# First stage of a pre-norm block: half of x ahead of W, outputs by halves as W's tiles come, and another order of sums in w3

**Trace summary.** One profiled execution on the slowest core, in us unless ns is written; L12 is line 12 of the kernel. 1 busy time (PEld: TensorE's weight loads), 2 busy tenths in 40 slices (PEclk: granted clock), 3 DMA queues, 4 the chain that ended last, 5 costly groups with the idle time before them and its releaser, 6 DMA issues.

```text
span 2328.1 us, 28490 instructions; the slowest of 8 cores (2301.1 to 2328.1 us)
## 1 busy us (share of the span) xinstructions
PE 2252.3 (97%) x10051; PEld 1010.3 (43%) x10256; DVE 1142.1 (49%) x1112; ACT 501.9 (22%) x711; POOL 369.5 (16%) x484
## 2 busy tenths in 40 slices
PE   5999999999999999999989999999999999999999
PEld 2434344444444444444434444444444444444444
DVE  7767896333334533333655679433333533333374
ACT  4445442111111111111102554111111111111100
POOL 0024452001000010000102456000010000100000
PEclk9888999999999999999999999999999999999999
DMA  7734554655658556565996445445454664544584
GB/s 237 151 85 63 105 86 79 110 93 99 105 86 172 92 98 106 87 111 88 193 186 123 78 82 93 88 87 117 82 106 99 145 122 82 110 95 92 110 200 123
DMA packets 87692, 259.94 MB, mean 112 GB/s; under 512 B 10497, under 2 KB 25857, under 8 KB 86274
## 3 DMA queue, kind: packets, MB, share of 16 engines
q0 software_dynamic: 50688, 184.57, 46.2%
q1 hardware_dynamic: 36002, 73.42, 10.8%
q10 hardware_dynamic: 864, 0.10, 0.0%
HBM read 408.00 MB, written 34.60 MB: 190 GB/s over the span
## 4 chain that ended last, share of the span: by engine, by line
PE 85%; DMA 5%; DVE 4%; issue 3%; SPq 1%; ACT 1%; POOL 1%; DVEq 0%; another core or an unknown queue 0%; ACTq 0%; POOLq 0%
PE ps L686 69%; PE ps L644 12%; PE ps L601 2%; DMA sl<-sp 1%; DMA sp<-tmp 1%; DMA sl<-xT 1%; DVE sums L803 1%; DMA tmp<-x1d 1%; DMA raw<-w3w 1%; SPq L415 1%; PE ps L579 1%; PE ps L581 1%; DVE sl L844 0%; DMA outT<-sl 0%; DVE sums L787 0%
## 5 line engine op out<-in xcount | busy, mean ns | idle before, releaser
L686 PE MATMUL ps<-sl,raw 128*128 128x512 bf16 x4515 | 1020.2, 381 | 19.8 <-POOL sl L551 6.5
L686 PE MATMUL ps<-sl,sums 128*128 128x512 bf16 x3387 | 765.9, 379 | 6.4 <-DVE sums L793 2.3
L686 PEld LDWEIGHTS ps<-sl,raw 128*128 128x128 bf16 x4608 | 451.6, 98 | 566.8 <-issue 28.5
L686 PEld LDWEIGHTS ps<-sl,sums 128*128 128x128 bf16 x3456 | 337.5, 98 | 411.5 <-issue 4.4
L644 PE MATMUL ps<-sl,raw 128*128 128x512 bf16 x1004 | 241.2, 391 | 11.0 <-DVE sl L844 5.4
L905 DVE TENSOR_TENSOR tmp<-ps,tmp 128x512 f32<-128x512 f32 x60 | 41.5, 692 | 379.5 <-PE ps L686 360.5
L644 PE MATMUL ps<-sl,sums 128*128 128x512 bf16 x753 | 182.7, 391 | 6.4 <-DVE sums L803 5.4
L507 POOL DMA_DIRECT2D raw<-h2w x128 | 67.5, 530 | 706.6 <-PE ps L686 682.7
L1218 ACT ACTIVATE sl<-ps,sh_sb 128x512 bf16<-128x512 f32 x64 | 44.0, 687 | 591.6 <-PE ps L686 562.4
L507 POOL DMA_DIRECT2D raw<-h1w x128 | 68.2, 535 | 620.7 <-PE ps L686 573.4
L644 PEld LDWEIGHTS ps<-sl,raw 128*128 128x128 bf16 x1024 | 100.7, 100 | 141.5 <-issue 47.4
(11 more groups left out here) (105 smaller groups left out, 1243.4 us busy)
## 6 DMA issues: line engine op xcount, KB each, us to landing
raw<-h1w POOLq DMA_DIRECT2D x128, 512.0 KB, 7.9
raw<-h2w POOLq DMA_DIRECT2D x128, 512.0 KB, 8.5
raw<-w POOLq DMA_DIRECT2D x64, 512.0 KB, 8.1
raw<-w3w POOLq DMA_DIRECT2D x32, 512.0 KB, 11.9
sp<-tmp SPq DMA_DIRECT2D x120, 128.0 KB, 9.5
x1d<-sl SPq DMA_DIRECT2D x16, 512.0 KB, 3.4
sl<-sp SPq DMA_DIRECT2D x8, 1024.0 KB, 8.9
sl<-sp SPq DMA_DIRECT2D x8, 896.0 KB, 11.7
```

What stands on the lines that cost most here:

```text
L686: m = e.matmul(one_bank(n, p), lhs(group_of(n), p)[:, k * P:(k + 1) * P], opnd(c, layer_of(i), RHS[p], k), start=(opens and k == 0), stop= ...
```

**Timings so far.**

| what | value |
|---|---|
| time, median of 3 runs | 2314.82 us (2314.78 to 2314.84) |
| profiled execution | 2329.64 us; slowest core's span 2328.1 us (cores: 2301.1 to 2328.1 us) |
| granted TensorE clock, mean of a core | 0.981 to 0.995; core 0: 1.00 up to 40 us, 0.81 to 0.83 from 40 to 200 us, 0.94 from 200 to 300 us |
| TensorE busy | 2252.3 us (97%) |
| VectorE / ScalarE / GpSimd busy | 1142.1 / 501.9 / 369.5 us |
| VectorE, residual of 128x1024: multiply, then add | 1224 and 1284 ns |
| VectorE, subtraction of 128x512 bf16, first stage | 420 ns |
| GpSimd, product of 128x512 bf16 (large layers) | 1605 ns |
| DMA in the first 20 us, 20 to 40, 40 to 60 | 247, 291, 173 GB/s |

**Computes.**

```python
def reference(x, W, bias, w1_w, w1_s, w2_w, w2_s, h1_w, h1_s, h2_w, h2_s, w3_w, w3_s):
    # x: (8, 2048, 1024); W: (1024, 1024); w1, w2: (4096, 1024); h1, h2: (4096, 4096); w3: (1024, 4096)
    h = layernorm(x) @ W.T + bias
    x = x + cumsum(h, axis=-1)                       # inside blocks of 1024, i.e. along one token's features
    n = layernorm(x)
    h = silu((n @ w1_w.T) * w1_s) * ((n @ w2_w.T) * w2_s)
    h = gelu((h @ h1_w.T) * h1_s)
    h = gelu((h @ h2_w.T) * h2_s)
    return x + (h @ w3_w.T) * w3_s                   # the ternary weights are -1, 0 or 1
```

**Patch.** SyncE loads the first half of chunk 0's x, then W, then the second half. VectorE casts the first half and only then scans W; GpSimd subtracts the first half's mean. TensorE goes through W's tiles as they come and adds each to all eight outputs of the first half ("HH", two outputs to a PSUM tensor), then takes the second half's column sums and its outputs in pairs. The residual of chunk 0 is made by halves, ScalarE casts the second half. In w3 the weight sums 1 and 2 of the next unit come after product 3's result, and the sums of chunk 1's x move from unit 49 to unit 51, in three parts; the load that they need moves behind the last residual load. Store counters are kept apart for even and odd units, and so the first unit of chunk 1 waits for the stores of even units only.

```diff
-    out = [("BIAS",), ("LN", 1, 0, 0), ("H0", 0), ("H0", 1), ("LN", 1, 0, 1), ("H0", 2)] + [("H", 0, o) for o in range(6)]
-    out += norm(1, 1) + [("H", 0, 6), ("H", 0, 7), ("H", 1, 0), ("H", 1, 1)] + norm(2, 0)
+    out = [("BIAS",), ("LN", 1, 0, 0)] + [("HH", 0, m) for m in range(4)] + [("LN", 1, 0, 1)]
+    out += [("HH", 1, m) for m in range(3)] + norm(1, 1) + [("HH", 1, 3), ("H", 1, 0), ("H", 1, 1)] + norm(2, 0)
...
-CHAINS = [k for k in tensor_order() if k[0] not in ("P", "H") or (k[0] == "H" and k[1:] not in ((0, 0), (0, 1), (0, 2)))
-          or (k[0] == "P" and opener(k[1], k[2]) == k[2])]
+CHAINS = [k for k in tensor_order() if k[0] != "P" or opener(k[1], k[2]) == k[2]]
 CHAIN_AT = {k: i for i, k in enumerate(CHAINS)}
-for _o in range(3):
-    CHAIN_AT["H", 0, _o] = CHAIN_AT["H0", _o]
...
-            for i in range(ND):
-                e.dma_start(out=w_raw(i), in_=wT[i * P:(i + 1) * P, :]).then_inc(s_wl[i], 16)
-            for h in range(2):
+            def load_half(h):
                 for i in range(ND):
                     e.dma_start(out=half(x_t(0, i), h), in_=xT[i * P:(i + 1) * P, h * HT:(h + 1) * HT]
                                 ).then_inc(s_x0l[h][i], 16)
+
+            load_half(0)
+            for i in range(ND):
+                e.dma_start(out=w_raw(i), in_=wT[i * P:(i + 1) * P, :]).then_inc(s_wl[i], 16)
+            load_half(1)
...
                         load_residual(0)
                         e.wait_ge(s_pe, PE_AT["P", n - 1, 4])
                         load_residual(1)
-                        if c == 0:
+                    elif j < 3:
+                        for b in range(4):
+                            e.wait_ge(s_out[(j - 1) % 2][b], 16 * (2 * c + 1))
+                        load_residual(j + 1)
+                        if c == 0 and j == 2:
                             e.wait_ge(s_xnst, 16)
                             e.dma_start(out=sl[PLACES[1, "h1"]["X"]][:, :], in_=xnd).then_inc(s_xnld, 16)
...
+            for i in range(ND):
+                e.wait_ge(a_mbf, ln_no(1, 0, 0))
+                e.tensor_tensor(half(xbf(0, i), 0), half(xbf(0, i), 0), half(mbf, 0), SUB).then_inc(g_xc, 1)
...
+            def attn_tile(h, o, i):
+
+                return e.matmul(half(bank(("HH", h, o // 2)), o % 2), w_cum(i)[:, o * P:(o + 1) * P], half(xbf(0, i), h),
+                                start=(i == 0), stop=(i == ND - 1), skip_group_check=True)
+
+            def attn_first():
+
+                for i in range(ND):
+                    e.wait_ge(v_wcum, i + 1)
+                    e.wait_ge(g_xc, i + 1)
+                    for o in range(ND):
+                        if i == 0 and o % 2 == 0:
+                            wait_banks(("HH", 0, o // 2))
+                        m = attn_tile(0, o, i)
+                        if i == ND - 1 and o % 2 == 1:
+                            m.then_inc(s_pe, 1)
+
+            def attn_second(j):
+                wait_banks(("HH", 1, j))
+                for i in range(ND):
+                    if j == 0:
+                        e.wait_ge(v_xc, xc_no(1, 0, i))
+                    for o in (2 * j, 2 * j + 1):
+                        m = attn_tile(1, o, i)
+                m.then_inc(s_pe, 1)
...
+            attn_first()
+            norm(1, 0, 1)
+            for j in range(3):
+                attn_second(j)
             norm(1, 1, 0)
             norm(1, 1, 1)
-            attn(0, 6)
-            attn(0, 7)
-            attn(1, 0)
-            attn(1, 1)
+            attn_second(3)
+            attn(0)
+            attn(1)
...
+            def center_second(i):
+                e.wait_ge(a_mbf, ln_no(1, 0, 1))
+                e.tensor_sub(half(xbf(0, i), 1), half(xbf(0, i), 1), half(mbf, 1)).then_inc(v_xc, 1)
...
+            def residual_half(o, h):
+
+                b, x = half(bank(("HH", h, o // 2)), o % 2), half(x_t(0, o), h)
+                e.wait_ge(s_pe, PE_AT["HH", h, o // 2])
                 if o == 0:
-                    e.wait_ge(a_exp, ln_no(1, c, 1))
-                    e.wait_ge(a_sq, sq_no(1, c, 1, ND - 1))
-                    e.wait_ge(v_xbf, xbf_no(c, 1, ND - 1))
-                e.tensor_tensor(h[:, :], h[:, :], root1(c), MUL).then_inc(v_t, 1)
-                e.wait_ge(v_t, ND * c + o + 1)
-                e.scalar_tensor_tensor(x_t(c, o), h[:, :], bias_sb[:, o:o + 1], x_t(c, o), ADD, ADD).then_inc(v_x1, 1)
+                    e.wait_ge(a_exp, ln_no(1, 0, h))
+                    e.wait_ge(a_sq, sq_no(1, 0, h, ND - 1))
+                    e.wait_ge(*xbf_done(0, h, ND - 1))
+                e.tensor_tensor(b, b, half(root1(0), h), MUL).then_inc(v_t, 1)
+                e.wait_ge(v_t, ND * h + o + 1)
+                e.scalar_tensor_tensor(x, b, bias_sb[:, o:o + 1], x, ADD, ADD).then_inc(v_x1 if h else v_xh, 1)
...
-                        e.wait_ge(s_out[b], 64)
+                        e.wait_ge(s_out[0][b], 32)
...
-                if q + 1 < NCH * NQ:
-                    weight_sum(q + 1, 1)
-                    weight_sum(q + 1, 2)
...
+                if c == 0 and j == 3:
+                    x_sums(1, (3, 2))
                 e.wait_ge(s_pe, PE_AT["P", n, 3])
                 e.wait_ge(v_r12, outs_upto(n))
                 e.scalar_tensor_tensor(x12, D, sa, x12, MUL, ADD).then_inc(v_c12, 1)
+                if q + 1 < NCH * NQ:
+                    weight_sum(q + 1, 1)
+                    weight_sum(q + 1, 2)
+                if c == 0 and j == 3:
+                    x_sums(1, (1,))
                 e.wait_ge(s_pe, PE_AT["P", n, 4])
                 e.wait_ge(v_r21, outs_upto(n))
                 e.scalar_tensor_tensor(x21, B, sb_, x21, MUL, ADD).then_inc(v_c21, 1)
-                if c == 0 and j == 1:
-                    x_sums(1)
+                if c == 0 and j == 3:
+                    x_sums(1, (4,))
...
+            for i in range(ND):
+                cast(0, i)
+            e.wait_ge(s_pe, PE_AT["BIAS",])
+            e.tensor_copy(bias_sb[:, :], bank(("BIAS",))[:, 0:ND]).then_inc(v_bias, 1)
             for i in range(ND):
                 e.wait_ge(s_wl[i], 16)
                 e.tensor_tensor_scan(w_cum(i), ones_row, w_raw(i), 0.0, MUL, ADD).then_inc(v_wcum, 1)
-
-            for i in range(ND):
-                cast(0, i, 0)
-            e.wait_ge(s_pe, PE_AT["BIAS",])
-            e.tensor_copy(bias_sb[:, :], bank(("BIAS",))[:, 0:ND]).then_inc(v_bias, 1)
-            for i in range(2):
-                cast(0, i, 1)
-            for i in range(ND):
-                center_half(i, 0)
-            variance(1, 0, 0)
-            for i in range(2, ND):
-                cast(0, i, 1)
-            for i in range(3):
-                cast(1, i, 0)
-            for i in range(ND):
-                center_half(i, 1)
-            variance(1, 0, 1)
-            for i in range(3, ND):
-                cast(1, i, 0)
+                if i == 0:
+                    variance(1, 0, 0)
             e.wait_ge(v_bias, 1)
             for o in range(6):
-                residual(0, o)
+                residual_half(o, 0)
+            variance(1, 0, 1)
+            for i in range(ND):
+                center_second(i)
+            for o in range(6, 8):
+                residual_half(o, 0)
+            for i in range(4):
+                cast(1, i)
+            for o in range(2):
+                residual_half(o, 1)
+            for i in range(4, 8):
+                cast(1, i)
+            for o in range(2, 6):
+                residual_half(o, 1)
+            for h in range(2):
+                variance(1, 1, h)
             for i in range(ND):
                 center(1, 1, i)
-            for h in range(2):
-                variance(1, 1, h)
-            residual(0, 6)
-            residual(0, 7)
-            residual(1, 0)
-            residual(1, 1)
+            for o in range(6, 8):
+                residual_half(o, 1)
+            residual(0)
+            residual(1)
...
             mean_of(1, 0, 0)
+            root(1, 0, 0)
             for i in range(ND):
                 square_half(i, 1)
-            root(1, 0, 0)
-            for i in range(2):
+                e.activation(half(xbf(0, i), 1), half(x_t(0, i), 1), AF.Copy).then_inc(a_xbf, 1)
+            mean_of(1, 0, 1)
+            root(1, 0, 1)
+            for i in range(ND):
                 e.wait_ge(s_x1l[i], 16)
                 square(1, 1, i)
-            mean_of(1, 0, 1)
-            root(1, 0, 1)
-            for i in range(2, ND):
-                e.wait_ge(s_x1l[i], 16)
-                square(1, 1, i)
 
             e.wait_ge(s_pe, PE_AT["LN", 1, 0, 1])
-            for o in range(4):
+            for o in range(6):
```

More of the change, by code:

```diff
@@ L217, in build_nc @@
         s_rx = [[sem("s_rx%d_%d" % (t, i)) for i in range(4)] for t in range(2)]
-        s_out = [sem("s_out%d" % i) for i in range(4)]
+        s_out = [[sem("s_out%d_%d" % (t, i)) for i in range(4)] for t in range(2)]
         s_pe = sem("s_pe")
@@ L223, in build_nc @@
```

(119 more changed lines are left out.)

1 line of the change is left out of this document (removed).

**Predicted.** The prediction took TensorE, 97% busy, to bound the kernel nearly everywhere; 12.5 us from the first stage plus 6.5 us from the turn made 19 us, so 2296 us, with a range of 2286 to 2307 us.

**Outcome.** The edit hardly moved the run time (-0.41%).

The change made the kernel a little faster: ratio 0.9959 to the kernel before, 95% interval [0.9942, 0.9977]. The undisturbed executions took 2302.42, 2306.07 and 2306.13 us against 2314.82 us before. In its other four executions, the profiled one (2472.49 us) among them, all cores of one die or of both had a lower clock and took 2465.61 to 2630.02 us; those are left out of the ratio. To compare like with like, rows of before are from core 5 (2301.1 us, 0.994); core 0 of the earlier rows had 0.81 to 0.83 from 40 to 200 us.

What follows compares the result with a forecast made beforehand.

Steps and rivals of the forecast that it cites:

- the first stage: Start of the kernel, where TensorE waits for loads and VectorE: 12.5 us gained at the first product of the large layers.
- the turn from chunk 0 to chunk 1: Unit 49's 6.0 us wait behind weight sums removed, and most of a 1.7 us store wait: 6.5 us counted.
- fit beside the eight scans of 2.27 us: First stage: GpSimd's eight subtractions, about 13 us, run beside VectorE's scans of W; first half's 64 matmuls end at 34 us.
- the forecast's lead: Second half's outputs start near 43.5 us, some 9.5 us earlier and 16 matmuls of 0.26 us further: 13.7 us together.
- the 134.1 us: Time taken as the first product of the large layers before the change, where 12.5 us of gain was counted.
- The clock as the way to a slower time: Denser work at the start lengthens core 0's 0.81 clock stretch some 130 us, costing 25 us: about 2321 us; slower 0.04.

**Why the prediction was right in its direction and wrong in its sum.**

**The outcome.** The forecast was 2296 us, 19 us faster, of which 12.5 in the first stage and 6.5 at the turn from chunk 0 to chunk 1. The undisturbed executions took 2302.4 to 2306.1 us against 2314.82: faster, with half the gain. That they lie inside the range of 2286 to 2307 is luck, since the two terms were wrong in opposite ways: with only the forecast's 6.5 us from the turn, 4.9 less than it gave, they would have taken some 2307 to 2311 us. The main cause of the measured outcome is the turn. With the w3 part of the change alone, the mean span of the eight cores fell from 2306.5 to 2295.1 us, by 11.4 us; with the new first stage alone it rose to 2309.3, by 2.8 us. With the whole change it was 2297.9 us, 8.6 less than before, so the two parts add up within the scatter of about 1 us.

**The turn: right wait, sized too small.** The forecast was that a result which TensorE needs would no longer stand behind weight sums that wait for their load. The trace shows that wait: VectorE had waited 9.73 us for the load and TensorE 6.2 us for VectorE. It is gone, and so is a wait of 1.2 us at chunk 1's first unit. The forecast counted 6.5 us, only the time in which TensorE stood still. The matmuls behind the wait were slow too: in the stretch of 10 us that holds it the granted clock was 0.66, with matmuls of up to 631 ns where the median is 379, and 32 matmuls took 8.84 us where the same 32 take 7.07 without the wait. That makes 6.2 + 1.2 + 1.8 = 9.2 us on this core. On the mean of the eight cores, in the two profiled executions, TensorE's waits from 1120 us to the end fell by more, from 18.4 to 8.8 us; with 1.8 us for the slow matmuls this comes to 11.3 of the 11.4 us. What is open is which edit removed the wait. The w3 part changes the order of the sums and also moves the load of chunk 1's x, and with it the last of the weights landed 15.3 us after its issue instead of 20.4. By these numbers the moved load alone would have left TensorE a wait of about 1.1 us, an estimate that no run tested.

**The first stage: the step that failed is the overlap of GpSimd and VectorE, and with it the pace of the first half.** The forecast said that GpSimd's eight subtractions, at 1605 ns each, "fit beside the eight scans of 2.27 us" and that the first half would be done at 34 us. It was done at 44.75 us, in steps of 3.09 us. GpSimd's subtraction took 3086 ns and VectorE's scan 2989 ns instead of 2270: side by side they held each other up. With the subtraction given to VectorE, the scans were back at 2286 ns, a step took 2.51 us although one engine now did both jobs, the first half was done at 40.06 us, and the mean core span fell to 2294.9 us, the level of the kernel with the w3 part alone. With GpSimd subtracting beside it for nobody, the steps rose to about 4.15 us while it worked, with VectorE's scan stretched from 2.28 to 3.12 us and its subtraction from 0.39 to 1.19. So the two engines take turns, at about 0.8 us for each operation of VectorE, and moving work from VectorE to GpSimd beside these scans lengthened both. The Trainium skill states this as a rule: "SBUF — State Buffer", section "SBUF: two separate sides", says that VectorE and GpSimd share one pair of ports as an exclusive lock, and that a VectorE operation with two inputs in SBUF takes it against a GpSimd operation that reads SBUF. The trace agrees: scan and subtraction both have two inputs in SBUF, and both were stretched. Where the Trainium skill says there that "the other fully blocks", the measurement is milder: a pair took 3.09 us and the scan alone 2.27, which leaves 0.82 us, while GpSimd's shortest subtraction of that shape in any of these runs was 1.03 us.

**Where the forecast's lead went.** The forecast had the second half's outputs start near 43.5 us, 9.5 us sooner than the outputs they replace and 16 matmuls further, a lead of 13.7 us, of which 12.5 would reach the large layers. On cores with an undisturbed clock they started at 53.71 us against 53.60 before, so the lead was 16 matmuls of 0.22 us, about 3.4 us; the pace of the first half took nearly all of the other 10.3, and the price of a matmul the rest. Another 6.3 us were lost from there to the first product of the large layers, which came at 115.5 us against 112.6. Chunk 1's first whole output waited 4.7 us, because ScalarE took the means of chunk 1 only after six casts and squares of chunk 0, and the 32 matmuls behind that wait took 8.75 us instead of about 7.07. The forecast had allowed 1.2 us for all of this.

**Smaller errors in the same terms.** Even alone, eight scans of 2.27 us are 18.2 us, and they started at 17.8 us because W now lands behind x; with the last tile's matmuls of 1.9 us that is 37.9 us, not 34. The forecast took its prices from core 0, whose clock was 0.81 there: 0.26 us a matmul, against 7.07 / 32 = 0.22 in a dense stretch at full clock. GpSimd's 1605 ns are the mean of 64 products on that core that took from 1148 to 3320 ns each, so the spread already showed that this price does not hold everywhere. And the 134.1 us that it took for the first product of the large layers are a later product of that core, whose first one started at 124.95 us; on cores 2 to 7 it started at 111.8 to 114.8. On core 5, TensorE was busy for 58.3 of the 59 us from 53 to 112 us before the change, so any new wait there shows in full.

**What was tried on the wait behind the first half.** With the means of chunk 1 taken after three casts and squares, the wait of 4.7 us went and the first product of the large layers came at 112.1 instead of 116.1 us, but the mean core span fell only from 2297.9 to 2296.0. With the subtraction on VectorE as well, the first product came at 108.4 us, 4.4 us ahead of before, but unit 16, the first of the layer h1, only 2.2 us ahead (335.3 against 337.5). Why that saving does not pass through is open, and no run showed that the rest of the 12.5 us could be had at all.

**The clock as the way to a slower time.** The forecast gave it 4%: a longer stretch at 0.81. On core 1, which kept its clock, the trace shows no such stretch: the mean was 0.95 over the first 125 us and 0.99 from 125 to 345 us.

**What to carry to other kernels.**

Before work is handed from VectorE to GpSimd, look at what VectorE does in that very stretch: beside scans and subtractions with two inputs in SBUF, GpSimd's time was not extra time, and the spacing of the waiting engine's steps (3.09 us here) shows the true pace better than either engine's mean from another stage. A result that TensorE waits for belongs ahead of sums that may wait for a load; the time won is the wait plus what the clock loses behind it. Take prices from a core whose clock is undisturbed, and check that the row taken as a mark is the first of its kind. When a change has two parts, time them apart: here one part gave 11.4 us and the other took 2.8, and the part that gave still holds two edits, either of which may remove most of the same wait.

**What the runs showed of the hardware.**

- A scan of 128x1024 (two inputs in SBUF) takes 2.27 us alone and 3.17 us (median of eight) beside GpSimd subtractions of 128x512 bf16, which then take 3.13 us at the median; a two-input subtraction of 128x512 bf16 on VectorE goes from 0.39 to 1.19 us. In the run with unused subtractions on GpSimd, each of VectorE's operations is lengthened by the same 0.8 us, whatever its own length.
- A wait of 6.25 us of TensorE in a dense stretch is followed by matmuls of up to 631 instead of 379 ns (granted clock 0.66 in the 10 us that hold it): 1.8 us more for the next 32. Behind a wait of 4.71 us the next 32 took 1.7 us more.
- Between undisturbed executions of one kernel the mean of the eight cores' spans scatters by 1 to 13 us and the time of the slowest core by 2 to 25 us. On that mean the parts of the change add up within about 1 us (-11.4 and +2.8 against -8.6).
